# A two-attention layer on one core: second attention's queries one pair ahead instead of two, its key statistics a unit later, and the null score folded into the first attention's minimum

## The chip, the core and the metric

The kernel runs on one core of a Trainium2 chip. Its engines are named as the profile names them: PE (TensorE, matmul; PEld is its weight load), DVE (VectorE), ACT (ScalarE), POOL (GpSimd) and SP (SyncE, here only a DMA queue). The metric is the device time of one execution in microseconds (us).

## The reference, cut to what matters

```python
def _L0_cond_ref(x, attn_bias, mask, g_in, null_attn_bias, null_kv, Wq, Wkv, Wo, g_out):   # first attention
    xn = layernorm(x, g_in)                          # x: 4 x 256 x 128, 16 heads of 64
    q = (xn @ Wq)...transpose(0, 2, 1, 3) * scale
    k, v = split(xn @ Wkv)                           # one key/value head for all heads
    k = concat(null key, k); v = concat(null value, v)
    sim = einsum(q, k) + concat(null_attn_bias, attn_bias)     # 257 columns, the null one first
    sim = masked and causal sim
    out = softmax(sim) @ v
    return layernorm(out @ Wo, g_out)

def _L0_ffn_ref(hidden_states, w_q, w_k, w_v, w_o, g1, g2, w_gate, w1, w3, w2):            # second attention, experts
    xn = rms(hidden_states, g1)
    q, k, v = xn @ qgroup(w_q).T, xn @ qgroup(w_k).T, xn @ qgroup(w_v).T   # 8 heads, 2 key/value heads of 128
    k = qgroup(k); q = rope(q); k = rope(k); v = qgroup(repeat(v))
    o = softmax(causal(q @ k.T / sqrt(128))) @ v
    h = hidden_states + o @ qgroup(w_o).T
    ...                                              # top 2 of 8 experts, weights by qgroup too
```

`qgroup` rounds groups of 128 numbers to 16 levels: it needs the group's maximum and minimum first, then a short chain on these statistics.

## The kernel before, in words

Each engine has its own program, written out by hand; the order inside an engine is the order of the code, and the engines meet only through semaphores. So a waiting instruction holds all that stands behind it on its engine.

**First attention.** Eight pairs of heads (`hp`), each in four units (`u`): units 0 and 1 are the lower query blocks (256 keys), 2 and 3 the upper ones (128 keys), each for two batches. Per unit: PE makes scores (`scores`, L1294 and L1302); DVE adds bias and mask, writes the negated scores to `px` and takes their minimum in four instructions (`add`, L838; each is followed by a read of its accumulator), after L833 has put the null score in the last column of `px`; `rowmax` (L846) takes the lower of that minimum and the null score into `negm`; ACT exponentiates (`exps`, L500, waits for `negm`); DVE inverts the sums (`invert`, L851); POOL multiplies (`normalise`, L385); PE transposes (`turn`, L1320); the transposed blocks go from PSUM to `pt` by ACT (bank 4, L508) and DVE (bank 5, L859); PE mixes the values (`mix`, L1338); ACT copies every second unit's mix to `oT` (`mix_copy`, L518), which frees PSUM bank 6 for the next unit-0 mix. PE also makes the next pair's queries (`queries`, L1284), which ACT copies (`q_copy`, L525). The weight statistics of the second part are spread over DVE between the units of pairs 0 to 4 (`weight_step`).

In slot `u` the engines work on different units: scores of `u`, exponentials of `u-1`, transposes and their copies of `u-3`, mix copies of `u-4`. ACT's slot 3 holds the copies of unit 0's transposes, the next pair's first query copy, and the mix copy of the previous pair's unit 3.

**Second attention.** 16 units `n`, two for each of eight pairs of a head pair and a half of the tokens: even `n` is the lower block (256 keys), odd `n` the upper (128). For each pair the queries are made in four products (`queries_b`, L1466 and L1467, two matmuls each: plain and rotated weights, two heads), each multiplied by cosines or sines from PSUM to `qa` or `qb` on DVE (`rope_q`, L1021), and summed into `qrT` on POOL (`rope_sum`, L411). From the third pair on all four products go through PSUM bank 7, so a product waits until DVE has read the one before. Scores (`scores_b`, L1481, L1483) need both sums of their pair. DVE takes the maximum (`rowmax_b`, L1033), ACT exponentiates (L652), DVE inverts (`invert_b`, L1039), POOL normalises (`normalise_b`, L416), PE turns (L1496), ACT and DVE copy (L661, L1047), PE mixes (`mix_b`, L1515). In slot `n` PE issues: turn of `n-3`, first product, scores of `n`, second product, mix of `n-3`. DVE issues: copy of `n-3`, first `rope_q`, `rowmax_b(n)`, second `rope_q`, `invert_b(n-1)`, then a step from the table `between` or of the experts' weights. POOL issues `normalise_b(n-1)`, then `rope_sum`, and in three slots the rotation of keys (`rope_keys`, L441 to L447).

The steps in `between` quantise keys and values in four groups: `kv_max` (L972), `kv_min` (L976, then the chain `levels`, L875 to L882, seven small instructions that each wait for the one before), `kv_low` (L1004), `kv_ints` (L1008). The experts' weights have the same steps, with a chain in `levels_c` (L1079 to L1085) behind `min13` (L1061).

Of the kernel before, what the change touches and what calls it, by code (L numbers as in the profile page):

```python
# [22 lines left out]
P = 128  # L23
# [6 lines left out]
def build(nc, x, bias, cond, mask, g_in, null_bias, Wq, Wkv, Wo, g_out, w_q, w_k, w_v, w_o,  # L30
# [19 lines left out]
    with ctx:  # L50
# [42 lines left out]
        lowest = [sb(f"lowest{u}", [P, 4]) for u in range(4)]  # L93
# [82 lines left out]
        s_scored, s_added, s_max, s_exp = sem("scored"), sem("bias_added"), sem("max_taken"), sem("exp_done")  # L176
# [157 lines left out]
        def _(pool):  # L334
# [156 lines left out]
        def _(act):  # L491
# [179 lines left out]
            for n in range(UNITS_B):  # L671
# [100 lines left out]
        def _(dve):  # L772
# [53 lines left out]
            def add(hp, u):  # L826
                i, bh, W = unit(u)
                dve.wait_ge(s_scored, hp * 4 + u + 1)
                dve.wait_ge(ev(f"bias{i}_masked"), hp + 1)
                if hp:  # L830
                    dve.wait_ge(s_turn, hp * 4 + u - 3)

                dve.tensor_reduce(px[u][:, :, W].rearrange("p (h b) -> p b h", b=2), null_scores(hp, i, bh).unsqueeze(3), AX.X, ALU.max)  # L833
                k = u % 2
                for hd in range(2):
                    for b2 in range(2):
                        n = 2 * hd + b2
                        ins = dve.tensor_tensor_reduce(px[u][:, n, 0:W], ps[:, 2 * k + hd, b2 * W:(b2 + 1) * W], bias_sb[i][:, hd, :],  # L838
                                                       -1.0, -MASKED, ALU.add, ALU.min, lowest[u][:, n:n + 1])
# [292 lines left out]
            for n in range(UNITS_B):  # L1132
# [12 lines left out]
                if n == 8:  # L1145
                    max13(0)
# [572 lines left out]
```

## Time and profile before

| | us |
|---|---|
| median of 2 runs (437.14 and 440.27) | 438.71 |
| the profiled execution's own time | 439.11 |
| its span, first to last instruction | 437.4 |
| PE busy / share of the span | 361.1 / 83% |
| DVE busy | 315.4 / 72% |
| ACT busy | 233.9 / 53% |
| POOL busy | 168.5 / 39% |

The mean granted clock of TensorE is 0.956 of full speed. The first attention runs from about 24 to 149 us, the second from about 177 to 300 us, the experts to the end. Stage and row times below are from the start of the span; the profiled execution's time is 1.7 us over its span. PE is busy for most of the span, but not alone at its limit: in both attentions it stands still for a microsecond or several at fixed places of each pair.

### The profile page before, as it was taken

How to read it: one execution, taken by the hardware profiler on the slowest of the kernel's cores; microseconds unless marked ns; L12 is line 12 of the kernel's file. 1: busy time of each engine (PE TensorE's matmuls, PEld its weight loads, DVE VectorE, ACT ScalarE, POOL GpSimd, SP SyncE). 2: the span in 40 equal slices, each digit the busy share in tenths (PEclk: the TensorE clock that was granted, in tenths of full speed). 3: DMA queues.
4: the chain of work that ended last, by engine and by line, in shares of the span. 5: the costliest groups of instructions: out<-in, count | busy, mean ns of one | idle time of the engine just before them, and what ended most of it. 6: DMA issues, size and time to landing. Idle time of an engine off the chain costs nothing.

```text
span 437.4 us, 7584 instructions
## 1 busy us (share of the span) xinstructions
PE 361.1 (83%) x2626; PEld 288.1 (66%) x2626; DVE 315.4 (72%) x827; ACT 233.9 (53%) x722; POOL 168.5 (39%) x137
## 2 busy tenths in 40 slices
PE   1479688868988896375979859988988999999996
PEld 1257465645667784154857748877877878888885
DVE  3476998687554357799697877468959989986564
ACT  0347587758886335443664705475536524536431
POOL 4114645475444142546675568342350040130000
PEclk9998999999999996978898969999989999999999
DMA  5810011001100020000000001304102100000001
GB/s 125 249 42 21 25 43 33 30 28 42 42 17 1 1 84 0 1 2 0 0 1 0 1 1 43 85 1 126 44 1 85 43 1 0 1 1 1 2 9 40
DMA packets 20869, 13.93 MB, mean 32 GB/s; under 512 B 2392, under 2 KB 19936, under 8 KB 20832
## 3 DMA queue, kind: packets, MB, share of 16 engines
q1 hardware_dynamic: 16016, 10.25, 8.1%
q10 hardware_dynamic: 4816, 3.21, 2.5%
q8 instruction: 21, 0.34, 0.3%
q14 instruction: 16, 0.13, 0.1%
HBM read 12.92 MB, written 0.52 MB: 31 GB/s over the span
## 4 chain that ended last, share of the span: by engine, by line
PE 55%; DVE 25%; issue 6%; ACT 6%; POOL 4%; DMA 2%; SPq 1%; DVEq 0%; ACTq 0%
PE ps L1338 4%; PE ps L1320 4%; PE ps L1643 4%; PE ps L1635 4%; PE ps L1515 3%; PE ps L1481 3%; DVE px L838 3%; PE ps L1521 3%; PE ps L1302 3%; PE ps L1610 3%; PE ps L1614 3%; PE ps L1611 2%; PE ps L1615 2%; PE ps L1284 2%; POOL px L385 2%
## 5 line engine op out<-in xcount | busy, mean ns | idle before, releaser
L385 POOL TENSOR_TENSOR px<-px,rec 128x1024 f32<-128x1024 f32 (+1 forms) x32 | 52.0, 1626 | 65.2 <-DVE rec L851 65.2
L731 ACT ACTIVATE oT<-ps,weight_stat 128x512 f32<-128x512 f32 x56 | 38.3, 686 | 50.8 <-PE ps L1611 50.6
L500 ACT ACTIVATE px<-px,negm 128x129 f32<-128x129 f32 (+1 forms) x128 | 56.6, 448 | 11.1 <-DVE negm L846 10.9
L1208 DVE SCALAR_TENSOR_TENSOR oT<-ps,weight_stat,oT 128x512 f32<-128x512 f32 x56 | 41.6, 748 | 22.1 <-ACT oT L731 15.8
L416 POOL TENSOR_TENSOR px<-px,rec 128x1024 f32<-128x1024 f32 (+1 forms) x16 | 30.5, 1904 | 36.9 <-DVE rec L1039 36.9
L1338 PE MATMUL ps<-pt,v_sb 128*64 128x128 f32 x384 | 28.9, 287 | 15.1 <-DVE pt L859 9.7
L1338 PEld LDWEIGHTS ps<-pt,v_sb 128*64 128x64 f32 x384 | 21.3, 140 | 26.7 <-DVE pt L859 12.6
L838 DVE CUSTOM_DVE_ANT_0 px<-ps,bias 128x128 f32<-128x128 f32 (+1 forms) x128 | 37.8, 351 | 0.0
L859 DVE COPY pt<-ps 128x512 f32<-128x512 f32 x32 | 22.0, 688 | 19.5 <-PE ps L1320 19.5
L1320 PE MATMUL ps<-identf,px 128*128 128x128 f32 x192 | 27.4, 279 | 4.1 <-POOL px L385 4.1
L1481 PE MATMUL ps<-kT,qrT 128*128 128x128 f32 (+1 forms) x128 | 30.1, 358 | 0.3 <-ACT kT L633 0.3
L1320 PEld LDWEIGHTS ps<-identf,px 128*128 128x128 f32 x192 | 21.1, 140 | 12.9 <-issue 10.1
L1515 PE MATMUL ps<-pt,kv_sb 128*128 128x256 f32 x96 | 25.3, 401 | 2.9 <-ACT pt L661 1.8
L411 POOL TENSOR_TENSOR qrT<-qa,qb 128x512 f32<-128x512 f32 x16 | 21.2, 1328 | 13.6 <-DVE qb L1021 13.6
L1302 PE MATMUL ps<-kT,qT 64*128 64x256 f32 (+1 forms) x256 | 26.4, 327 | 0.0
L652 ACT ACTIVATE px<-ps,negm 128x256 f32<-128x256 f32 (+1 forms) x64 | 26.1, 439 | 0.0
L1481 PEld LDWEIGHTS ps<-kT,qrT 128*128 128x128 f32 x128 | 21.3, 201 | 5.6 <-issue 1.3
L500 ACT ACTIVATION_READ_ACCUMULATOR px<-px,negm 128x1 f32 x128 | 24.4, 191 | 0.0
L1284 PE MATMUL ps<-xnT,wq_p 128*128 128x512 f32 x32 | 19.3, 685 | 6.0 <-ACT xnT L494 5.8
L1033 DVE TENSOR_REDUCE negm<-ps 128x4 f32<-128x1024 f32 (+1 forms) x16 | 15.2, 953 | 10.9 <-PE ps L1483 10.9
L1515 PEld LDWEIGHTS ps<-pt,kv_sb 128*128 128x128 f32 x96 | 18.3, 197 | 7.0 <-ACT pt L661 2.3
L1302 PEld LDWEIGHTS ps<-kT,qT 64*128 64x128 f32 x256 | 21.0, 191 | 1.3
(237 smaller groups left out, 939.3 us busy)
## 6 DMA issues: line engine op xcount, KB each, us to landing
wraw<-in_L_ffn_w SPq DMA_DIRECT2D x12, 192.0 KB, 2.7
bias<-in_fside_16xSxS ACTq DMA_DIRECT2D x7, 256.0 KB, 2.6
bias<-in_fside_16xSxS ACTq DMA_DIRECT2D x7, 128.0 KB, 2.1
k_rot<-in_L_ffn_w SPq DMA_DIRECT2D x2, 448.0 KB, 3.3
kv_sb<-in_L_ffn_w SPq DMA_DIRECT2D x2, 448.0 KB, 3.6
kv_sb<-in_L_ffn_w SPq DMA_DIRECT2D x4, 192.0 KB, 3.0
x_sb<-in_x SPq DMA_DIRECT2D x2, 256.0 KB, 2.9
wq_full<-in_L_cond_Wq SPq DMA_DIRECT2D x1, 512.0 KB, 4.7
```

Source lines behind the costliest of these rows:

```text
L385: pool.tensor_tensor(px[u][:, :, 0:W], px[u][:, :, 0:W], rec[u][:].unsqueeze(2).to_broadcast([P, 4, W]), ALU.mult).then_inc(s_norm, 1)
L416: pool.tensor_tensor(px[u][:, :, 0:W], px[u][:, :, 0:W], rec[u][:].unsqueeze(2).to_broadcast([P, 4, W]), ALU.mult).then_inc(ev("normalised ...
L500: ins = act.activation(px[u][:, k, 0:W + 1], px[u][:, k, 0:W + 1], ACT.Exp, bias=negm[u][:, k:k + 1], scale=-1.0, accum_out=sums[u][:, k:k ...
L731: act.activation(gate[n % NBUF], ps[:, 2 * (n % 2), :], ACT.Silu, scale=st[n // (2 * FG) % 2][:, 2, s:s + 1]).then_inc(ev("gate_ready"), 1)
L838: ins = dve.tensor_tensor_reduce(px[u][:, n, 0:W], ps[:, 2 * k + hd, b2 * W:(b2 + 1) * W], bias_sb[i][:, hd, :], -1.0, -MASKED, ALU.add, A ...
L1208: dve.scalar_tensor_tensor(out=up[n % NBUF], in0=ps[:, 2 * (n % 2) + 1, :], scalar=st[n // (2 * FG) % 2][:, 2, FG + s:FG + s + 1], in1=gat ...
L1284: pe.matmul(ps[:, 7, :], wq_p[:], xnT[:, half * HALF:(half + 1) * HALF], start=True, stop=True).then_inc(s_q, 1)
L1302: ins = pe.matmul(ps[:, 2 * k + hd, b2 * W:(b2 + 1) * W], qT[r, t * P:(t + 1) * P], keys[r, b * N:b * N + W], start=False, stop=(b2 == 1), ...
L1320: ins = pe.transpose(ps[:, bank, (n % 4) * P:(n % 4 + 1) * P], px[u][:, hd * 2 + b2, jt * P:(jt + 1) * P], identf[:])
L1338: ins = pe.matmul(ps[hd * DH:(hd + 1) * DH, 6, at * P:(at + 1) * P], v_sb[:, t, :], pt[u % 2][:, blk(i, hd, b2, jt), :], start=(jt == 0), ...
L1481: pe.matmul(ps[:, bank, c0:c0 + W], qrT[n // 2 % 3][:, hd, t * P:(t + 1) * P], kT[:, kv, b * N:b * N + W], start=True, stop=False)
L1515: ins = pe.matmul(mixed[:, :, b2, :], kv_sb[:, t, KVH + kv, :], probs[:, :, b2, jt, :], start=(jt == 0), stop=(jt == i))
```

## The change

It has three parts.

1. **The null score as the start of the minimum (first attention).** The four instructions of `add` take the null score of their row as the initial value, a `[128, 1]` operand from `snull`, in place of the constant `-MASKED`, and write `negm` themselves. `rowmax` goes, 32 instructions; `exps` waits for `add`. L833 stands ahead of the wait for the scores.
2. **The mix copy earlier on ACT (first attention).** In each slot `mix_copy` stands ahead of the copy of the transposes and of `q_copy`.
3. **The second attention's order.** Slot `n` makes the queries of pair `n//2 + 1`, not `n//2 + 2`. Ahead of the loop PE makes four products, not eight, and DVE's four `rope_q` of pair 1, `kv_low(1, 0)` and `kv_ints(1, 0)` move into slots 0 and 1. The steps of `between`, those of the experts' first weights, ACT's scaling and POOL's key rotation each come one slot later. The loop's last queries stand in slot 13, not 11.

```diff
@@ exps: wait
-                act.wait_ge(s_max, hp * 4 + u + 1)
+                act.wait_ge(s_added, hp * 4 + u + 1)
@@ ACT, pair
                 for u in range(4):
+                    after(mix_copy, hp, u, 4)
                     after(turned_copy_a, hp, u, 3)
                     if u == 3 and not last:
                         q_copy(hp + 1, 0)
-                    after(mix_copy, hp, u, 4)
                     after(exps, hp, u, 1)
@@ DVE, add and rowmax
             def add(hp, u):
                 i, bh, W = unit(u)
+                if hp:
+                    dve.wait_ge(s_turn, hp * 4 + u - 3)
+                dve.tensor_reduce(px[u][:, :, W].rearrange("p (h b) -> p b h", b=2), null_scores(hp, i, bh).unsqueeze(3), AX.X, ALU.max)
                 dve.wait_ge(s_scored, hp * 4 + u + 1)
                 dve.wait_ge(ev(f"bias{i}_masked"), hp + 1)
-                if hp:
-                    dve.wait_ge(s_turn, hp * 4 + u - 3)
-
-                dve.tensor_reduce(px[u][:, :, W].rearrange("p (h b) -> p b h", b=2), null_scores(hp, i, bh).unsqueeze(3), AX.X, ALU.max)
...
                         ins = dve.tensor_tensor_reduce(px[u][:, n, 0:W], ps[:, 2 * k + hd, b2 * W:(b2 + 1) * W], bias_sb[i][:, hd, :],
-                                                       -1.0, -MASKED, ALU.add, ALU.min, lowest[u][:, n:n + 1])
+                                                       -1.0, snull[:, t, h:h + 1], ALU.add, ALU.min, negm[u][:, n:n + 1])
                 ins.then_inc(s_added, 1)
-
-            def rowmax(hp, u):
-
-                i, bh, W = unit(u)
-                dve.wait_ge(s_added, hp * 4 + u + 1)
-                dve.tensor_tensor(negm[u][:].rearrange("p (h b) -> p b h", b=2), lowest[u][:].rearrange("p (h b) -> p b h", b=2),
-                                  null_scores(hp, i, bh), ALU.min).then_inc(s_max, 1)
@@ POOL, second attention
             rope_keys(0, 0)
-            rope_sum(1, 0)
-            rope_sum(1, 1)
             for n in range(UNITS_B):
                 if n:
                     normalise_b(n - 1)
-                if n // 2 + 2 < 2 * PAIRS_B:
-                    rope_sum(n // 2 + 2, n % 2)
-                if n in (1, 5, 9):
+                if n // 2 + 1 < 2 * PAIRS_B:
+                    rope_sum(n // 2 + 1, n % 2)
+                if n in (2, 6, 10):
...
@@ DVE, second attention
             kv_max(1, 0, link)
             kv_min(1, 0, link)
-            for hd in range(2):
-                for k in range(2):
-                    rope_q(1, hd, k)
-            kv_low(1, 0, link)
-            kv_ints(1, 0, link)
...
-            between = {0: [(kv_max, 0, 1)], 1: [(kv_min, 0, 1)], 2: [(kv_low, 0, 1)], 3: [(kv_ints, 0, 1)], 4: [(kv_max, 1, 1)],
-                       5: [(kv_min, 1, 1)], 6: [(kv_low, 1, 1)], 7: [(kv_ints, 1, 1)],
-                       }
+            between = {0: [(kv_low, 1, 0), (kv_ints, 1, 0)], 1: [(kv_max, 0, 1)], 2: [(kv_min, 0, 1)], 3: [(kv_low, 0, 1)], 4: [(kv_ints, 0, 1)],
+                       5: [(kv_max, 1, 1)], 6: [(kv_min, 1, 1)], 7: [(kv_low, 1, 1)], 8: [(kv_ints, 1, 1)]}
...
@@ PE, second attention
-            for f in range(4):
+            for f in range(2):
                 for k in range(2):
-                    queries_b(f // 2, f % 2, k)
+                    queries_b(0, f, k)
             turn_keys(0, 0)
-            pe.wait_ge(ev("q_rotated"), 8)
...
-                more = n // 2 + 2 < 2 * PAIRS_B
+                more = n // 2 + 1 < 2 * PAIRS_B
                 if more:
-                    queries_b(n // 2 + 2, n % 2, 0)
+                    queries_b(n // 2 + 1, n % 2, 0)
                 scores_b(n)
                 if more:
-                    queries_b(n // 2 + 2, n % 2, 1)
+                    queries_b(n // 2 + 1, n % 2, 1)
+                if n == 3:
+                    pe.wait_ge(ev("q_rotated"), 8)
```

Where instructions move, the order on an engine is shown in rows of line, operation and names with buffer numbers. First ACT around slot 3 of a middle pair of the first attention, before and then now (`oT<-ps,vn_c` is the mix copy, `pt0<-ps` the copy of transposes, `qT<-ps` the query copy):

```order
L500 ACTIVATE px1,sums1<-px1,negm1 128x257 x4
L540 ACTIVATE wraw<-wraw,q_stat 128x128
L534 DMA bias1<-in_fside_16xSxS_0 128x2x256
L508 ACTIVATE pt0<-ps 128x512
L525 ACTIVATE qT<-ps 128x512
L518 ACTIVATE oT<-ps,vn_c 128x4x128
L500 ACTIVATE px2,sums2<-px2,negm2 128x129 x4
```

```order
L497 ACTIVATE px1,sums1<-px1,negm1 128x257 x4
L537 ACTIVATE wraw<-wraw,q_stat 128x128
L531 DMA bias1<-in_fside_16xSxS_0 128x2x256
L515 ACTIVATE oT<-ps,vn_c 128x4x128
L505 ACTIVATE pt0<-ps 128x512
L522 ACTIVATE qT<-ps 128x512
L497 ACTIVATE px2,sums2<-px2,negm2 128x129 x4
```

The mix copy has moved from behind the two other copies to ahead of them.

Then POOL in slots 3 to 5 of the second attention, before and then now. `px` rows are `normalise_b`, `qrT` rows are `rope_sum`; pair `p` lies in `qrT` number `p % 3`, so the scores of units 4 and 5 read `qrT2`, those of units 6 and 7 `qrT0`.

```order
L416 TENSOR_TENSOR px2<-px2,rec2 128x4x256
L411 TENSOR_TENSOR qrT0<-qa1,qb1 128x512
L416 TENSOR_TENSOR px3<-px3,rec3 128x4x128
L411 TENSOR_TENSOR qrT1<-qa0,qb0 128x512
L416 TENSOR_TENSOR px0<-px0,rec0 128x4x256
L411 TENSOR_TENSOR qrT1<-qa1,qb1 128x512
```

```order
L415 TENSOR_TENSOR px2<-px2,rec2 128x4x256
L410 TENSOR_TENSOR qrT2<-qa1,qb1 128x512
L415 TENSOR_TENSOR px3<-px3,rec3 128x4x128
L410 TENSOR_TENSOR qrT0<-qa0,qb0 128x512
L415 TENSOR_TENSOR px0<-px0,rec0 128x4x256
L410 TENSOR_TENSOR qrT0<-qa1,qb1 128x512
```

The instructions are the same, but the sum in an odd slot now makes the second half of the very pair that PE scores in the next slot; before, it made one that is read two slots later.

## Rows read from the trace of the kernel before

**Rows 1.** The second attention by stretch: engine busy time with instructions, granted clock, DMA.
```profile
206.00:268.00 62.00, 51.94 (x277) 43.14 (x276) 48.98 (x69) 32.79 (x125) 40.71 (x28) 0.88 0.01 2
```

**Rows 2.** Timeline, first attention, slot 3: start, duration, instruction, idle time before it.
```profile
119.23 0.66 PE L1338 MATMUL ps<-pt,v_sb 128*64 128x128 f32 x8
...
120.11 1.09 PE L1320 MATMUL ps<-identf,px 128*128 128x128 f32 x8 [0.22 <-POOL px L385]
...
121.24 0.60 ACT L508 ACTIVATE pt<-ps 128x512 f32<-128x512 f32 x1 [0.64 <-PE ps L1320]
121.24 0.69 DVE L859 COPY pt<-ps 128x512 f32<-128x512 f32 x1 [0.68 <-PE ps L1320]
...
122.21 0.69 ACT L518 ACTIVATE oT<-ps,vn_c 128x512 f32<-128x512 f32 x1
...
123.04 1.09 PE L1338 MATMUL ps<-pt,v_sb 128*64 128x128 f32 x16 [1.18 <-ACT oT L518]
```

**Rows 3.** All waits for one releaser: total us, times, longest.
```profile
PE ps L1338 <- ACT oT L518: 5.4, 5, 1.2
```

**Rows 4.** Groups of DVE instructions: busy us, mean ns of one, idle before.
```profile
L838 DVE CUSTOM_DVE_ANT_0 px<-ps,bias 128x256 f32<-128x256 f32 x64 | 23.2, 419 | 0.0
...
L846 DVE TENSOR_TENSOR negm<-lowest,snull 128x4 f32<-128x4 f32 x32 | 5.0, 156 | 0.0
...
L1021 DVE SCALAR_TENSOR_TENSOR qa<-ps,q_stat,cs_feat 128x512 f32<-128x512 f32 x16 | 11.9, 745 | 5.3 <-PE ps L1467 5.3
...
L1126 DVE TENSOR_TENSOR y_sb<-ps,y_sb 128x512 f32<-128x512 f32 x2 | 1.3, 674 | 0.0
```

**Rows 5.** Timeline, second attention, slots 4 and 5 up to slot 6.
```profile
214.87 0.67 PE L1481 MATMUL ps<-kT,qrT 128*128 128x256 f32 x2
...
217.26 1.23 DVE L1033 TENSOR_REDUCE negm<-ps 128x4 f32<-128x1024 f32 x1 [1.47 <-PE ps L1483]
...
221.50 0.68 DVE L1033 TENSOR_REDUCE negm<-ps 128x4 f32<-128x512 f32 x1
...
222.42 0.75 DVE L1021 SCALAR_TENSOR_TENSOR qb<-ps,sq_swap,cs_feat 128x512 f32<-128x512 f32 x1 [0.23 <-PE ps L1467]
...
223.33 1.90 POOL L416 TENSOR_TENSOR px<-px,rec 128x1024 f32<-128x1024 f32 x1 [1.75 <-DVE rec L1039]
...
224.85 0.59 PE L1481 MATMUL ps<-kT,qrT 128*128 128x256 f32 x2
...
225.19 1.27 POOL L411 TENSOR_TENSOR qrT<-qa,qb 128x512 f32<-128x512 f32 x1
```

**Rows 6.** Timeline: start and end of the statistics chain, and PE behind it.
```profile
223.17 1.19 DVE L976 TENSOR_REDUCE kv_stat<-kv_sb 128x8 f32<-128x1024 f32 x1
...
229.10 0.17 DVE L882 TENSOR_SCALAR kv_stat<-kv_stat 128x8 f32<-128x8 f32 x1
...
230.59 0.50 PE L1466 MATMUL ps<-x_hi,wqrT 128*128 128x512 f32 x1 [3.46 <-DVE qa L1021]
```

**Rows 7.** The same chain of the experts' weights: its first and last instruction.
```profile
249.01 1.99 DVE L1061 TENSOR_REDUCE weight_stat<-wraw 128x14 f32<-128x1792 f32 x1
...
255.15 1.11 DVE L1085 TENSOR_SCALAR weight_stat<-weight_stat 128x14 f32<-128x14 f32 x1
```

**Rows 8.** A normalisation on POOL beside a DVE instruction with two inputs in SBUF.
```profile
237.99 2.79 POOL L416 TENSOR_TENSOR px<-px,rec 128x1024 f32<-128x1024 f32 x1 [2.34 <-DVE rec L1039]
```

**Rows 9.** The start of the scores of units 0, 2 and 14.
```profile
190.48 0.64 PE L1481 MATMUL ps<-kT,qrT 128*128 128x256 f32 x2
...
199.20 0.59 PE L1481 MATMUL ps<-kT,qrT 128*128 128x256 f32 x2
...
278.77 0.60 PE L1481 MATMUL ps<-kT,qrT 128*128 128x256 f32 x2
```

**Rows 10.** DVE's first `rope_q` of pair 1, behind the first chain.
```profile
185.67 0.75 DVE L1021 SCALAR_TENSOR_TENSOR qa<-ps,q_stat,cs_feat 128x512 f32<-128x512 f32 x1
```

**Rows 11.** PE's waits for DVE to free bank 7, over the kernel: total us, times, longest.
```profile
PE ps L1466 <- DVE qa L1021: 20.2, 9, 5.4
```

More of the change, by code:

```diff
@@ L92, in build @@
         negm = [sb(f"negm{u}", [P, 4]) for u in range(4)]
-        lowest = [sb(f"lowest{u}", [P, 4]) for u in range(4)]
         sums = [sb(f"sums{u}", [P, 4]) for u in range(4)]
@@ L175, in build @@
         s_q, s_qev = sem("q_product"), sem("q_copied")
-        s_scored, s_added, s_max, s_exp = sem("scored"), sem("bias_added"), sem("max_taken"), sem("exp_done")
+        s_scored, s_added, s_exp = sem("scored"), sem("bias_added"), sem("exp_done")
         s_rec, s_norm, s_turn = sem("sum_inverted"), sem("probs_normalised"), sem("probs_turned")
@@ L468, in _ @@
                     normalise_b(n - 1)
-                if n // 2 + 2 < 2 * PAIRS_B:
-                    rope_sum(n // 2 + 2, n % 2)
-                if n in (1, 5, 9):
-                    rope_keys(*{1: (1, 0), 5: (0, 1), 9: (1, 1)}[n])
-                if n == 10:
+                if n // 2 + 1 < 2 * PAIRS_B:
+                    rope_sum(n // 2 + 1, n % 2)
+                if n in (2, 6, 10):
+                    rope_keys(*{2: (1, 0), 6: (0, 1), 10: (1, 1)}[n])
+                if n == 11:
                     scale13(0)
@@ L675, in _ @@
                     mix_copy_b(n - 4)
-                if n in (2, 6):
-                    scale_kv(n // 6, 1)
+                if n in (3, 7):
+                    scale_kv(n // 7, 1)
                 if n:
                     exps_b(n - 1)
-                if n in (0, 4, 8):
-                    dequantise_kv(*{0: (1, 0), 4: (0, 1), 8: (1, 1)}[n])
+                if n in (1, 5, 9):
+                    dequantise_kv(*{1: (1, 0), 5: (0, 1), 9: (1, 1)}[n])
                 if n in (3, 7, 11):
@@ L827, in add @@
                 i, bh, W = unit(u)
-                dve.wait_ge(s_scored, hp * 4 + u + 1)
-                dve.wait_ge(ev(f"bias{i}_masked"), hp + 1)
                 if hp:
@@ L833, in add @@
                 dve.tensor_reduce(px[u][:, :, W].rearrange("p (h b) -> p b h", b=2), null_scores(hp, i, bh).unsqueeze(3), AX.X, ALU.max)
+                dve.wait_ge(s_scored, hp * 4 + u + 1)
+                dve.wait_ge(ev(f"bias{i}_masked"), hp + 1)
                 k = u % 2
@@ L867, in pair @@
                     after(invert, hp, u, 1)
-                    rowmax(hp, u)
                     if u == 0 and hp == 0:
@@ L1134, in _ @@
                     turned_copy_b(n - 3)
-                more = n // 2 + 2 < 2 * PAIRS_B
+                more = n // 2 + 1 < 2 * PAIRS_B
                 if more:
-                    rope_q(n // 2 + 2, n % 2, 0)
+                    rope_q(n // 2 + 1, n % 2, 0)
                 rowmax_b(n)
                 if more:
-                    rope_q(n // 2 + 2, n % 2, 1)
+                    rope_q(n // 2 + 1, n % 2, 1)
                 if n:
@@ L1144, in _ @@
                     work(a, b, link)
-                if n == 8:
+                if n == 9:
                     max13(0)
-                if n == 9:
+                if n == 10:
                     min13(0)
                     levels_c(0, slice(0, 2 * FG))
-                if n == 11:
+                if n == 12:
                     low13(0)
-                if n == 12:
+                if n == 13:
                     ints13(0)
@@ L1537, in _ @@
                     turn_b(n - 3)
-                more = n // 2 + 2 < 2 * PAIRS_B
+                more = n // 2 + 1 < 2 * PAIRS_B
                 if more:
-                    queries_b(n // 2 + 2, n % 2, 0)
+                    queries_b(n // 2 + 1, n % 2, 0)
                 scores_b(n)
                 if more:
-                    queries_b(n // 2 + 2, n % 2, 1)
+                    queries_b(n // 2 + 1, n % 2, 1)
+                if n == 3:
+                    pe.wait_ge(ev("q_rotated"), 8)
                 if n >= 3:
```

1 line of the change is left out of this document (added).

## The prediction

> **What bounds the kernel now.** I read the chain of waits first, then the table of waits, then the timeline at the places named there. In both attentions PE carries most of the chain, with hand-overs to DVE, POOL and ACT at fixed places of each pair; between 206 and 268 us PE is busy 51.9 of 62 us at a mean granted clock of 0.88, DVE 49.0, POOL 40.7 [rows 1]. So a change is worth what it does to these hand-overs. The largest sum in the table of waits is PE at a query product, 20.2 us in nine waits, all for DVE to free bank 7 [rows 11]. In the first attention PE's mix waits 5.4 us in five waits for ACT's mix copy [rows 3].
>
> **First attention, the mix copy.** In slot 3 the turn of unit 0 starts at 120.11 on PE, and both of its copies start at 121.24; DVE's is done at 121.93. But the mix starts at 123.04, because ACT first copies the transposes, then the queries, and only at 122.21 the old mix, which PE had finished at 119.89 [rows 2]. With the mix copy ahead, ACT can do it in the gap of 0.64 us before 121.24 [rows 2], and what is late next is DVE's copy: 121.93 plus the 0.14 us that PE took behind ACT's end (122.90 to 123.04), so about 122.05. That is 1.0 us, in five pairs [rows 3]: **-5.0 us**. The other pairs wait for DVE's copy, and gain nothing there. The gain is kept: behind the mix stand PE's own products and turns, whose inputs were ready before.
>
> **First attention, the null score.** `rowmax` goes: 32 instructions of 156 ns [rows 4], 5.0 us of DVE. In return 128 instructions read a `[128, 1]` operand. No row shows this instruction with one. The nearest are of the same kind, one PSUM and one SBUF input at 512 columns: 745 ns with such an operand, 674 without [rows 4]. So 0.07 us each, 0.28 us a unit, against 0.16 saved by the removal and up to 0.15 by L833, which may now run during the wait. Bounds: nothing and twice that; I take 0.07. On the path the two don't meet evenly: POOL's normalisation, for which PE waits at 120.11, starts behind `add` and `invert` and did so before `rowmax` too. So that path gets 0.28 - 0.15 = about 0.1 us a pair, 0.9 over seven, and two pairs with weight steps, where DVE sets the pace, about 0.2 more each: **+1.4 us**. First attention in all: -3.6 us, with bounds of -7 (operand free) and 0 (operand twice as dear).
>
> Here a rule of the Trainium skill is to be weighed. DVE read PSUM, a SBUF tensor and such an operand in L1021 while POOL was busy two thirds of the time, and the sixteen average 745 ns with no sign of a wait [rows 1, 4]. The Trainium skill (SBUF — State Buffer, SBUF: two separate sides) says that a DVE instruction "with two SBUF inputs" and a GpSimd one exclude each other for their whole length. If the operand counted as the second input, the new `add` would stand behind POOL; by the row it does not.
>
> **Second attention, what one pair ahead means.** Take slots 4 to 6 [rows 5]. The scores of unit 4 start at 214.87, those of unit 6 at 224.85: 10.0 us, and PE is never far from busy. In slot 5 DVE writes the last product to `qb` at 222.42, POOL normalises unit 4 from 223.33 and only then sums, from 225.19 to 226.46. Before, nobody needed that sum until unit 8. After the change it is the second half of the queries of unit 6, whose scores began at 224.85. So PE will wait there, in each pair, for a path through DVE and POOL. Its length, from the start of an even unit's scores, all from [rows 5] unless said:
> - scores to `rowmax_b`, 217.26 - 214.87 = 2.4; `rowmax_b` 1.15 (1.23 less the overlap of about 0.08 with the next), `rope_q` 0.67, `invert_b` 0.1: **4.3 us**;
> - the step from `between`, 1.2 us for one on a group of keys (as L976 [rows 6]);
> - slot 5: the `pt` copy 0.62, `rope_q` 0.65, odd `rowmax_b` 0.6, `rope_q` 0.67, `invert_b` 0.1: **2.6 us**;
> - POOL: 0.2 to start, 1.9 and 1.27, hand-over to PE: **3.3 us**.
>
> Together 11.4 us where PE's own work is 10.0. Slots 4 and 5, and 8 and 9, are of this kind.
>
> **The statistics chain.** It takes 223.17 to 229.27, 6.1 us, for work of small tiles, and DVE holds PE's next product until 230.59 [rows 6]. It now comes one slot later, in an even slot, behind the shorter normalisation of an odd unit, which is about 0.8 us shorter; as the chain keeps step with POOL's instructions I take 5.3 us. It doesn't shorten the path above, it lies on it, ahead of the `pt` copy: 4.3 + 5.3 + 2.6 + 3.3, and 0.3 because I let PE's product behind such a stop come at the lower clock, and 0.9 because `kv_low`, with two inputs in SBUF, runs beside the normalisation, which then takes 2.8 instead of 1.9 [rows 8]: 16.7 us, for slots 2 and 3 and slots 6 and 7. The chain of the experts' weights, 249.01 to 256.26, 7.3 us [rows 7], less the same 0.8 gives 4.3 + 6.4 + 2.6 + 3.3 + 0.3 = 16.9 for slots 10 and 11. Slots 12 and 13 had no queries and now have: with `low13` (2.0 us, as L1061 [rows 7]) and a normalisation stretched by 1.7 beside `ints13`, 13.9 us. From unit 2 to unit 14 that is 2 x 11.4 + 2 x 16.7 + 16.9 + 13.9 = 87.0 us, where it was 278.77 - 199.20 = 79.6 [rows 9]: **+7.4 us**.
>
> **Its start.** DVE's first chain ends at 185.67 in both [rows 10]. Before, DVE then went on with pair 1, and PE had four products ahead of the keys' turn; the scores of unit 0 began at 190.48 [rows 9]. Now the turn of the keys comes first and I put these scores at 187.7, 2.8 us earlier. But DVE idles until they are there (to 190.5, part of it at half clock), then does `rowmax_b` 1.15, `rope_q` 0.67, `kv_low` and `kv_ints` 2 x 1.2 and about 0.6 for POOL beside them, and slot 1's 0.65, 0.6, 0.67 and 0.1: 197.4. POOL's 3.3 (a little more, for ACT's exponentials are done) and hand-overs give 201.1 for the scores of unit 2, against 199.20 [rows 9]: **+1.9 us**. The 2.8 us are given back because work that stood in DVE's free time now stands behind the first scores.
>
> **The sum.** -3.6 + 7.4 + 1.9 = +5.7 us. The profiled execution took 439.11, so 444.8; it lies 0.4 over the median of 438.71, so against that **444.5 us**, 1.3% slower. The end of the second attention and the experts keep their order. The loads issued on SP wait for the keys' turn of slot 11 and for `ints13`; they move with them, far ahead of their use.
>
> **Rivals.**
> - *A. The sum comes early enough (not slower).* If DVE's odd slots run ahead of PE, the sum is there when PE is and the second attention costs 2 us instead of 9.3: 437.5. It decides at the sum's end against the next even scores: for it, they miss by only 1.6 us in slot 5; against it, the miss is there with DVE free, and each chain makes it worse [rows 5, 6]. 17%.
> - *B. The stops cost clock (slower by over 2%).* PE's mean granted clock is 0.88 here [rows 1]: part of the time it ran at the lower of its two levels (1.2 instead of 2.4 GHz), as behind the stop of 3.46 us. If the new waits of 1.5 us a pair keep it down, the even scores, 2.2 us, take 4.3 in some pairs, and they lie on the path: three to four times 1.5 us, so 450.5. It decides by whether the granted clock of 206 to 268 falls under 0.8. 17%.
> - *C. The operand makes `add` exclude POOL.* By the row of L1021 it does not; if it did, 32 bursts of which some 40% meet one of POOL's 1.9 us, half of it each, are 10 to 12 us, most of it on the path: 454. The rule behind it is the one above, of the Trainium skill (SBUF — State Buffer, SBUF: two separate sides). 4%.
> - *D. The operand is free (-7 in the first attention), and the 2.8 us of the earlier start are kept with nothing lost behind it*: 439.1 - 9.8 = 429.3. That is where "over 2% faster" would lie. 3%.
>
> My forecast 57%, with its own range of 440.5 to 448.5; 2% for the rest.
>
> **Range and chances.** The range reaches into A and B: 438 to 452 us. What a measurement of this kernel can tell from no change is about 2%, that is 429.9 to 447.5. Over 2% faster: D and a little, 3%. Over 2% slower: B nearly whole, C, and the upper part of my own case (12%): 32%. Within: 65%.
>
> **What the profile after would show.** First attention: no waits of PE's mix for ACT's mix copy; `add` at 0.49 us for 256 columns, not 0.42; the stage 3 to 4 us shorter. Second attention: new waits of PE's scores for POOL's `qrT`, seven of them, 1 to 2 us each; the waits at PE's products for `qa` still there, three of 3 to 4 us; unit 0's scores 2 to 3 us earlier than 190.48 less what the first attention gained, and units 2 and 14 later by 2 and 9 us against the stage's start. I am wrong if POOL's sums of odd slots end before PE's turn of `n-3` does, or if the chain, in its new slot, comes out far under 5.3 us.

## The result, and the profile after

The changed kernel takes 455.13 us (median of 11 runs, 452.58 to 458.02) against 438.68 for the kernel before on the same chip (10 runs): ratio 1.0372, 95% interval [1.0338, 1.0406]. That is 3.7% slower, where 1.3% was forecast, and outside the range. The profiled execution took 456.69 us with a span of 454.9. Of the runs below one execution (450.29 us, in the run with only the queries one pair ahead) was in a slower state of the core; it is in that run's median of 444.87 (444.28 without it), and in no ratio.

The second attention's first product starts at 176.30 us, before at 176.51, and the loss lies behind it. (In the six runs below that leave the first attention untouched this product starts anywhere from 174.5 to 177.2 us, so this row does not size the first attention; the runs of each part do.) PE's rows of after at which the scores of units 0, 2, 4, 6 and 14 start (start, duration, instruction, idle before), with the product ahead of unit 2 and a later piece of unit 14, answer to [rows 9]:

```profile
187.25 1.19 PE L1464 MATMUL ps<-kT,qrT 128*128 128x256 f32 x2
...
198.65 0.80 PE L1449 MATMUL ps<-x_hi,wqT 128*128 128x512 f32 x1 [4.44 <-DVE qb L1010]
...
201.92 1.22 PE L1464 MATMUL ps<-kT,qrT 128*128 128x256 f32 x2 [2.05 <-POOL qrT L410]
...
222.42 0.60 PE L1464 MATMUL ps<-kT,qrT 128*128 128x256 f32 x2
...
234.00 0.70 PE L1464 MATMUL ps<-kT,qrT 128*128 128x256 f32 x2 [1.49 <-POOL qrT L410]
...
295.97 0.70 PE L1464 MATMUL ps<-kT,qrT 128*128 128x256 f32 x2 [1.94 <-POOL qrT L410]
...
297.42 1.16 PE L1464 MATMUL ps<-kT,qrT 128*128 128x256 f32 x2
```

From one even unit's scores to the next, in us, by the traces:

| units | before | forecast | after |
|---|---|---|---|
| first product to 2 | 22.7 | 24.6 | 25.6 |
| 2 to 4 (chain) | 15.7 | 16.7 | 20.5 |
| 4 to 6 | 10.0 | 11.4 | 11.6 |
| 6 to 8 (chain) | 15.1 | 16.7 | 18.3 |
| 8 to 10 | 10.8 | 11.4 | 11.7 |
| 10 to 12 (chain of the experts) | 16.8 | 16.9 | 17.5 |
| 12 to 14 | 11.3 | 13.9 | 14.6 |
| 14 to the experts' first turn | 21.6 | 21.6 | 23.3 |

The pairs without a chain (4 to 6, 8 to 10) came within 0.3 us of the forecast; those with the key statistics' chain did not. The stretches of the second attention in the profile after (its second row answers to [rows 1]; the columns are the same; the first row of the kernel before follows):

```profile
177.00:206.00 29.00, 16.01 (x55) 10.17 (x55) 17.88 (x24) 10.30 (x39) 11.69 (x9) 0.68 0.00 1
206.00:268.00 62.00, 45.85 (x241) 36.84 (x240) 43.99 (x62) 30.86 (x118) 32.88 (x24) 0.90 0.00 1
```
```profile
177.00:206.00 29.00, 16.42 (x67) 10.44 (x67) 26.99 (x37) 12.83 (x47) 18.16 (x15) 0.85 0.01 1
```

and PE's largest waits over the kernel (total us, times, longest), answering to [rows 3] and [rows 11]:

```profile
PE ps L1449 <- DVE qa L1010: 18.2, 6, 5.7
...
PE ps L1464 <- POOL qrT L410: 8.0, 5, 2.1
PE ps L1321 <- DVE pt L849: 6.9, 9, 1.6
PE ps L1435 <- POOL k_rot L446: 6.1, 1, 6.1
```

PE's mix no longer waits for ACT's mix copy. The wait for POOL's sum is new, as is one of 6.1 us for the first turn of the keys, which now stands ahead of most products. PE stands still for the sum five times, not seven: ahead of units 4 and 12 its own work behind the chain's stop ends no earlier than the sum.

**A chain pair, row by row.** From the scores of unit 2 (201.92) to those of unit 4 (222.42) the timeline after shows:

```profile
204.11 1.17 PE L1464 MATMUL ps<-kT,qrT 128*128 128x256 f32 x2
...
206.49 1.23 DVE L1022 TENSOR_REDUCE negm<-ps 128x4 f32<-128x1024 f32 x1 [5.83 <-PE ps L1466]
...
208.37 1.19 DVE L965 TENSOR_REDUCE kv_stat<-kv_sb 128x8 f32<-128x1024 f32 x1
...
209.54 1.27 POOL L410 TENSOR_TENSOR qrT<-qa,qb 128x512 f32<-128x512 f32 x1
...
209.59 1.23 DVE L864 TENSOR_TENSOR kv_stat<-kv_stat 128x8 f32<-128x8 f32 x1
...
210.76 1.27 POOL L440 TENSOR_TENSOR k_rot<-kv_sb,cs_tok 128x512 f32<-128x512 f32 x1
210.86 1.19 DVE L865 TENSOR_SCALAR kv_stat<-kv_stat 128x8 f32<-128x8 f32 x1
211.98 1.41 POOL L443 TENSOR_TENSOR wq_full<-kv_sb,cs_tok 128x256 f32<-128x256 f32 x2
212.09 0.20 DVE L866 RECIPROCAL kv_stat<-kv_stat 128x8 f32<-128x8 f32 x1
...
213.45 0.17 DVE L870 TENSOR_SCALAR kv_stat<-kv_stat 128x8 f32<-128x8 f32 x1
213.47 1.28 POOL L446 TENSOR_TENSOR k_rot<-k_rot,wq_full 128x512 f32<-128x512 f32 x1
213.66 1.11 DVE L871 TENSOR_SCALAR kv_stat<-kv_stat 128x8 f32<-128x8 f32 x1
...
216.08 0.79 PE L1449 MATMUL ps<-x_hi,wqrT 128*128 128x512 f32 x1 [5.65 <-DVE qa L1010]
...
217.10 3.62 PE L1498 MATMUL ps<-pt,kv_sb 128*128 128x256 f32 x8
217.34 0.75 DVE L1010 SCALAR_TENSOR_TENSOR qb<-ps,sq_swap,cs_feat 128x512 f32<-128x512 f32 x1 [0.72 <-PE ps L1450]
218.00 0.17 DVE L1028 RECIPROCAL rec<-sums 128x4 f32<-128x4 f32 x1
...
218.25 2.79 POOL L415 TENSOR_TENSOR px<-px,rec 128x1024 f32<-128x1024 f32 x1 [3.51 <-DVE rec L1028]
...
221.00 1.27 POOL L410 TENSOR_TENSOR qrT<-qa,qb 128x512 f32<-128x512 f32 x1
```

The order is the one that the prediction laid out. Its lengths are not:
- scores to `rowmax_b`: 4.6 us instead of 2.4. Each of the four pieces of `scores_b(2)` takes 1.2 us, at half the clock, behind PE's stops of 4.44 and 2.05 us; with these stops partly filled the four take 0.65 to 0.7 (see the run on the clock).
- the chain, 208.37 to 214.77: 6.4 us instead of 5.3. POOL's normalisation is indeed shorter (1.05 us against 1.9). But steps of the chain end one by one with the POOL instructions beside them (L864 at 210.82, L410 at 210.81; L865 at 212.05, L440 at 212.03; L871 at 214.77, L446 at 214.75). Before, the first step behind the `kv_min` reduction ended with the normalisation, and the last began just ahead of the rotation's last instruction and took 0.17 us; now the normalisation is over as that first step starts, and the last step meets that instruction. One POOL instruction less at the front, one more at the end.
- the odd slot's DVE work, 214.8 to 218.2: 3.4 instead of 2.6; PE's product behind the stop takes 0.79 and 0.63 us instead of 0.50 and 0.40, and `qb` waits 0.72 for it.

2.2 + 1.1 + 0.8, less the 0.3 that the prediction had set aside for the clock, is the 3.8 us between 16.7 and 20.5. In the second chain pair the scores ran at full clock, the chain and the odd slot came out the same, and it took 18.3, 1.6 more than forecast.

### The profile page after: what moved, and what is told of

It is laid out like the page before. It is cut to its first block, busy times and chain, and to the rows that moved or that the text cites. A ratio compares the mean times of both kernels' runs of the same rounds, so it can differ in the third digit from the quotient of the medians.

```text
span 454.9 us, 7550 instructions
## 1 busy us (share of the span) xinstructions
PE 367.9 (81%) x2626; PEld 290.8 (64%) x2626; DVE 319.7 (70%) x795; ACT 234.3 (51%) x722; POOL 168.6 (37%) x137
## 4 chain that ended last, share of the span: by engine, by line
PE 45%; DVE 18%; POOL 16%; issue 12%; ACT 4%; DMA 1%; SPq 1%; DVEq 0%; POOLq 0%; ACTq 0%
POOL px L415 5%; POOL qrT L410 4%; DVE px L835 4%; PE ps L1627 4%; PE ps L1303 4%; PE ps L1321 4%; PE ps L1619 3%; PE ps L1285 3%; PE ps L1594 3%; PE ps L1464 2%; PE ps L1598 2%; POOL px L384 2%; PE ps L1267 2%; PE ps L1595 2%; PE ps L1599 2%
## 5 line engine op out<-in xcount | busy, mean ns | idle before, releaser
L835 DVE CUSTOM_DVE_ANT_0 px<-ps,bias,snull 128x128 f32<-128x128 f32 (+1 forms) x128 | 45.6, 411 | 5.0 <-PE ps L1285 4.4
L1464 PE MATMUL ps<-kT,qrT 128*128 128x128 f32 (+1 forms) x128 | 34.8, 397 | 8.0 <-POOL qrT L410 8.0
L1464 PEld LDWEIGHTS ps<-kT,qrT 128*128 128x128 f32 x128 | 22.2, 212 | 16.3 <-POOL qrT L410 10.7
L1303 PEld LDWEIGHTS ps<-identf,px 128*128 128x128 f32 x192 | 22.0, 145 | 14.5 <-issue 11.1
L1498 PE MATMUL ps<-pt,kv_sb 128*128 128x256 f32 x96 | 28.1, 437 | 2.8 <-ACT pt L658 1.9
L410 POOL TENSOR_TENSOR qrT<-qa,qb 128x512 f32<-128x512 f32 x16 | 21.2, 1326 | 16.1 <-DVE qb L1010 16.1
L658 ACT ACTIVATE pt<-ps 128x512 f32<-128x512 f32 x12 | 7.2, 596 | 37.5 <-PE ps L1479 37.5
L1498 PEld LDWEIGHTS ps<-pt,kv_sb 128*128 128x128 f32 x96 | 21.2, 225 | 8.1 <-ACT pt L658 2.3
L1267 PE MATMUL ps<-xnT,wq_p 128*128 128x512 f32 x32 | 20.3, 720 | 4.3 <-ACT xnT L491 4.2
```

The lines of the kernel that those rows point to most:

```text
L410: pool.tensor_tensor(qrT[p % 3][:, hd, :], qa[f % 2][:], qb[f % 2][:], ALU.add).then_inc(ev("q_summed"), 1)
L1303: ins = pe.transpose(ps[:, bank, (n % 4) * P:(n % 4 + 1) * P], px[u][:, hd * 2 + b2, jt * P:(jt + 1) * P], identf[:])
L1464: pe.matmul(ps[:, bank, c0:c0 + W], qrT[n // 2 % 3][:, hd, t * P:(t + 1) * P], kT[:, kv, b * N:b * N + W], start=True, stop=False)
L1498: ins = pe.matmul(mixed[:, :, b2, :], kv_sb[:, t, KVH + kv, :], probs[:, :, b2, jt, :], start=(jt == 0), stop=(jt == i))
```

## The experiments

All ratios stand against the kernel before in the same rounds. A difference in us behind a ratio is what the ratio is over or under 1, times 438.2 us.

**Each part alone.** The second attention's whole change on the kernel before:

```diff
-                more = n // 2 + 2 < 2 * PAIRS_B
+                more = n // 2 + 1 < 2 * PAIRS_B
...
-                if n in (2, 6):
-                    scale_kv(n // 6, 1)
+                if n in (3, 7):
+                    scale_kv(n // 7, 1)
```

> The whole change of the second attention on the kernel before, first attention untouched. If the first attention's two edits brought nothing net (its last product ends within 0.2 us of before in the changed kernel) and all of the 16.4 us is the second attention's, this run gives 454 to 457 us against 438.7 (ratio 1.035 to 1.042). If the first attention's gain is real but was eaten by the clock or by a knock-on (my prediction's -3.6 us), this one comes out slower than the changed kernel, near 458 to 460. The theory of the clock says scores of unit 0 and 2 again at half clock (four pieces of 1.07 us and more); the theory of the wait for queries says scores of unit 4, 8, 12 some 4 us later after their predecessors than before, whatever the clock.

455.63 us, ratio 1.0416 [1.0368, 1.0464], +18.2 us. The second attention is the whole loss, and about twice the 9.3 us of my sum.

The mix copy alone (`mix_copy` ahead of `turned_copy_a` in ACT's loop):

> The copy of the mixed heads ahead of the copy of the turned probabilities in the first attention, alone. My prediction: five pairs at 1.0 us each earlier, -5.0 us: 433.7 (ratio 0.989). The rival (the time saved at PE's wait is given back in the same pair at the wait for the turned copy, which now comes later by the length of the mix copy): -0 to -2 us, 437 to 439. The granted clock of the first attention (0.99 before, 0.97 changed) says whether PE lost it through this edit.

434.61 us, ratio 0.9937 [0.9907, 0.9967], -2.8 us: between the -5.0 of my prediction and the 0 to -2 of the rival. Over 24 to 149 us PE's idle time at the mix fell from 15.1 to 11.0 us, the group of the kernel with the copy early first, the kernel before second:

```profile
L1338 PE MATMUL ps<-pt,v_sb 128*64 128x128 f32 x384 | 28.9, 287 | 11.0 <-DVE pt L859 5.7 <-issue 4.4 <-ACT pt L508 0.8
```
```profile
L1338 PE MATMUL ps<-pt,v_sb 128*64 128x128 f32 x380 | 28.7, 287 | 15.1 <-DVE pt L859 9.7 <-ACT oT L518 5.4
```

That is 4.1 us, not 5.0: in five mixes PE now waits 0.2 us for ACT's copy of the probabilities, which comes later. And PE lost 1.7 us at 97 us, at the lower clock, behind a stop of 2.2 us that the kernel before has too; the same three instructions in the run and in the kernel before:

```profile
96.01 1.10 PE L1338 MATMUL ps<-pt,v_sb 128*64 128x128 f32 x16 [2.21 <-issue]
97.04 2.08 PE L1284 MATMUL ps<-xnT,wq_p 128*128 128x512 f32 x2
98.91 1.76 PE L1320 MATMUL ps<-identf,px 128*128 128x128 f32 x8
```
```profile
95.77 1.09 PE L1338 MATMUL ps<-pt,v_sb 128*64 128x128 f32 x16 [2.21 <-DVE pt L859]
96.79 1.12 PE L1284 MATMUL ps<-xnT,wq_p 128*128 128x512 f32 x2
97.75 1.04 PE L1320 MATMUL ps<-identf,px 128*128 128x128 f32 x8
```

The null score alone, and the operand alone:

```diff
-  -1.0, -MASKED, ALU.add, ALU.min, lowest[u][:, n:n + 1])
+  -1.0, snull[:, t, h:h + 1], ALU.add, ALU.min, negm[u][:, n:n + 1])
```

(the second run writes `lowest`, and keeps `rowmax`).

> The null score as initial value of the minimum alone, the second minimum left out, the null scores' own maximum ahead of the wait for the scores. My prediction: +1.4 us, 440.1 (ratio 1.003). If the operand's 60 ns on each of 128 instructions all lay on the path it would be +7.7 less 32 small minimums at 0.1 to 0.2 us (-3.2 to -6.4): +1.3 to +4.5. If DVE is not what bounds those pairs: within 0.5 us of before.

> The same result as before: the null score is the initial value, and the second minimum stays (it changes nothing then). It is the cost of the operand alone: 128 instructions 60 ns longer, 7.7 us of DVE time in all. If DVE sets the end of each unit of the first attention, +5 to +8 us (444 to 446.5); if DVE is covered by PE and ScalarE most of the time, under +2 us. The difference to the run without the second minimum is what leaving that out gives back.

440.20 us, 1.0046 [1.0024, 1.0067], +2.0 us; and 442.44 us, 1.0104 [1.0069, 1.0139], +4.6 us. So the operand costs 4.6 us of its 7.7 us of DVE time, a little under the 5 to 8 expected if DVE set every unit's end. Leaving `rowmax` out, with L833 ahead of the wait (only the first run has that too), gives 2.6 back. The size of one operand was well placed, 60 ns for 70; rows of after, answering to [rows 4]:

```profile
L835 DVE CUSTOM_DVE_ANT_0 px<-ps,bias,snull 128x256 f32<-128x256 f32 x64 | 27.1, 479 | 5.0 <-PE ps L1285 4.4 <-POOL bias L379 0.6
L835 DVE CUSTOM_DVE_ANT_0 px<-ps,bias,snull 128x128 f32<-128x128 f32 x64 | 18.5, 343 | 0.0
```

The three parts sum to 18.2 - 2.8 + 2.0 = 17.4 us, against 16.3 for all together.

**The two halves of the second attention's change.** Statistics, key rotation and ScalarE's steps one slot later, queries still two pairs ahead; and queries one pair ahead, all else in its old slot:

```diff
+  between = {1: [(kv_max, 0, 1)], 2: [(kv_min, 0, 1)], ...}      # the first run
```
```diff
-  rope_q(n // 2 + 2, n % 2, 0)
+  rope_q(n // 2 + 1, n % 2, 0)                                   # the second run
```

> Queries stay two pairs ahead; the key statistics, the keys' rotation, the two steps on ScalarE and the experts' first statistics steps come one slot later, as in the changed kernel. Theory 1 (the loss comes from queries one pair ahead; a chain one slot later has the same slack as before): within 2 us of before, 437 to 441. Theory 2 (the chain now stands between an even unit's maximum and its sums, ahead of ScalarE's exponentials of the even unit, and costs PE by itself): two chain pairs at 3 to 4 us each, 444 to 447.

> Queries one pair ahead; all statistics steps in their old slots. Theory 1: nearly all of the 17 to 18 us, 452 to 456. Theory 3 (the two parts multiply: the chain only lies on the path because it stands in an even slot, behind the first half of the queries and ahead of the second; in the odd slot it runs in the shadow of the sum on GpSimd and of the next scores): about two chains of 6 us less than the whole change, some 443 to 447.

440.81 us, 1.0074 [1.0049, 1.0099], +3.2 us; and 444.87 us, 1.015 [1.0109, 1.019], +6.6 us. The first lies at the upper end of theory 1's range, the second inside theory 3's. The whole costs 18.2, so 8.4 us belong to neither alone, as theory 3 has it.

The two runs are not quite the whole, though: `kv_low(1, 0)` and `kv_ints(1, 0)`, which the whole change moves into slot 0, stand ahead of the loop in both. From the first product to unit 2's scores it takes 22.7 and 23.1 us in the two runs and 25.3 in the whole; that part, some 2 of the 8.4 us, can't be told apart from this third move. The rest lies in the two pairs with the key statistics' chain: 17.2 and 17.2 us with the late chain, 14.8 and 14.2 with one pair ahead, and 20.4 and 18.6 with both, where the two effects added would give 16.3 in each.

In the second run the same chain stands in the odd slot 1, and its middle runs while PE computes the scores of unit 2; PE does not wait for its end:

```profile
196.39 1.19 DVE L874 TENSOR_SCALAR kv_stat<-kv_stat 128x8 f32<-128x8 f32 x1
...
197.61 1.22 PE L1476 MATMUL ps<-kT,qrT 128*128 128x256 f32 x2 [2.54 <-POOL qrT L411]
...
200.22 0.17 DVE L880 TENSOR_SCALAR kv_stat<-kv_stat 128x8 f32<-128x8 f32 x1
...
212.44 0.70 PE L1476 MATMUL ps<-kT,qrT 128*128 128x256 f32 x2 [1.95 <-POOL qrT L411]
```

From unit 2 to 4 it takes 14.8 us, less than the 15.7 before, though unit 2's scores ran at half the clock here too; in the whole change, 20.4. What this run loses stands in PE's seven waits for the sum, 12.7 us in all.

**What the scores wait for.** POOL's two instructions of a slot exchanged, on the whole change:

```diff
+                if n // 2 + 1 < 2 * PAIRS_B:
+                    rope_sum(n // 2 + 1, n % 2)
                 if n:
                     normalise_b(n - 1)
-                if n // 2 + 1 < 2 * PAIRS_B:
-                    rope_sum(n // 2 + 1, n % 2)
```

> The whole change of the second attention, but in each slot GpSimd sums the queries ahead of normalising the unit before. Each odd slot's sum then starts when the last rotated product is there and not behind 1.9 to 2.8 us of normalisation: by the timeline of the changed kernel the sum ahead of unit 4 would start at about 218.1 instead of 221.00, so 2.9 us, the others 1.5 to 2.5, in seven pairs: 13 us if nothing is late next, 441 to 444; if the odd unit's turn, which waits for that normalisation, becomes late instead, half of it, 447 to 450. If the sum on GpSimd isn't what the scores wait for: no change, 455.

449.40 us, 1.0264 [1.0226, 1.0301], +11.6 us: 6.6 of the 18.2 are gone, and with them every wait of scores for `qrT`. The two pairs without a chain are back at 10.0 and 9.9 us, from 11.7 and 11.6. The total lies in the second of the expected ranges, but not for its reason: in PE's table of waits no turn of the second attention waits for POOL. The chain pairs still take 19.1 and 17.0 instead of 20.4 and 18.6, and what they gained is about what their chain lost: its first step now starts 0.1 us ahead of the normalisation and takes 0.17 us instead of 1.23, and the whole chain 5.2 us instead of 6.4. In these pairs the sum is early, and PE comes late by itself: behind its stop for the chain it has its own product, a mix, the keys' turn, unit 1's turn and one more product to do before unit 4's scores.

```profile
208.40 0.17 DVE L873 TENSOR_TENSOR kv_stat<-kv_stat 128x8 f32<-128x8 f32 x1
...
208.50 1.04 POOL L416 TENSOR_TENSOR px<-px,rec 128x512 f32<-128x512 f32 x1
...
213.67 0.79 PE L1458 MATMUL ps<-x_hi,wqrT 128*128 128x512 f32 x1 [4.42 <-DVE qa L1019]
...
215.75 2.24 POOL L411 TENSOR_TENSOR qrT<-qa,qb 128x512 f32<-128x512 f32 x1 [2.27 <-DVE qb L1019]
...
219.85 0.67 PE L1473 MATMUL ps<-kT,qrT 128*128 128x256 f32 x2
```

ScalarE's scaling of the keys behind the exponentials instead of ahead:

```diff
-                if n in (3, 7):
-                    scale_kv(n // 7, 1)
                 if n:
                     exps_b(n - 1)
+                if n in (3, 7):
+                    scale_kv(n // 7, 1)
```

> The whole change of the second attention, with ScalarE's scaling of the key group behind the exponentials of the unit before it instead of ahead of them. In the changed kernel the exponentials of units 2 and 6 start some 7 us after their maximum, because that scaling waits for the statistics chain. If this is what makes the chain and the one-pair lead multiply, the two chain pairs fall from 20.5 and 18.3 us by 3 us each and the time to about 449. If it is DVE's own order (the rotations of the next slot and the reciprocal stand behind the chain anyway): within 1 us of 455.

456.38 us, 1.0408 [1.0372, 1.0445]: no change. The exponentials of unit 2 start at 207.77 instead of 213.25, but the reciprocal that needs them stands behind the chain on DVE: 216.75 here, 216.57 there. So ScalarE's wait for the chain, which looks like the culprit in the timeline, costs nothing that can be measured. The run with the scaling late, then the one without:

```profile
207.77 0.47 ACT L650 ACTIVATE px<-ps,negm 128x256 f32<-128x256 f32 x1
...
216.75 0.17 DVE L1037 RECIPROCAL rec<-sums 128x4 f32<-128x4 f32 x1
```
```profile
213.25 0.45 ACT L650 ACTIVATE px<-ps,negm 128x256 f32<-128x256 f32 x1
...
216.57 0.17 DVE L1037 RECIPROCAL rec<-sums 128x4 f32<-128x4 f32 x1
```

**The clock.** 20 idle matmuls in PE's stops, on the whole change of the second attention:

```diff
+            def filler(count):
+                for _ in range(count):
+                    pe.matmul(ps[:, 3, :], identf[:], woT[:, 0:4, :], start=True, stop=True)
```

> The whole change of the second attention, plus 20 matmuls with no use (512 columns, identity by the output weights, into bank 3, never read) in PE's long stops: 4 ahead of the first keys' turn, 3 and 1 ahead of unit 2's products and scores, 4 in each of slots 3, 7 and 11. The result is the same. Theory of the clock: the scores of units 0 and 2 come at 0.54 to 0.6 us a piece instead of 1.07 to 1.2, the mix behind the stops at half its time, the granted clock of 177 to 206 us rises from 0.71 to over 0.95, and the time falls by 5 to 7 us, to 449 to 451. If the clock only shows the stops and costs nothing on the path: 455 or more. If the filler itself is late for what waits: slower than 456.

452.49 us, 1.0332 [1.03, 1.0365], +14.5 us, so 3.7 less, where 5 to 7 were expected. The granted clock of 177 to 206 us is 0.94 instead of 0.71 (stretch of this run, then of the one without):

```profile
177.00:206.00 29.00, 21.84 (x93) 13.62 (x93) 20.18 (x28) 9.52 (x35) 13.41 (x11) 0.94 0.00 1
```
```profile
177.00:206.00 29.00, 16.38 (x58) 10.58 (x57) 17.72 (x24) 9.15 (x35) 11.69 (x9) 0.71 0.00 1
```

Unit 2's scores start with 0.70 us for two matmuls instead of 1.22, and 2 to 4 takes 17.8 us instead of 20.4. Three of unit 0's four stayed at 1.2; 2.7 us of stop were left ahead of the turn. This run has a granted clock of 0.98 from 206 to 282 us, and still loses 14.5 us; so the clock that this run gave back is a fifth of the loss, and unit 0's is not in it.

**A version that uses this.** Queries one pair ahead, statistics in their old slots, the sum ahead of the normalisation, the mix copy early; the same with idle matmuls in two stops; and, for comparison, the kernel before with only the mix copy and the sum moved:

> A version from what the runs show: queries one pair ahead with all statistics steps in their old slots, GpSimd's sum ahead of its normalisation, and the mix copy ahead of the probabilities' copy in the first attention. From the one-ahead run alone (444.9): its seven waits for the sum are 12.7 us, and if the sum first takes them away as in the whole change it saves some 6 to 9 us there, and the mix copy 3 us more: 433 to 436, against 434.6 for the mix copy alone. If the odd units' turn becomes late instead: 438 to 441.

> The version before, plus 6 idle matmuls of 512 columns in PE's stop of 6.1 us ahead of the first keys' turn and 2 in the one ahead of the products of slot 2. If the scores of unit 0 came at half the clock because the 4 idle matmuls of the earlier run left 2.7 us of stop behind them, they now take 0.6 us a piece and the time falls by 2 to 3 us against that version; if those scores don't lie on the path, or the filler comes late for the turn, it stays or rises by up to 1.

> The kernel before, still two pairs ahead, with the mix copy early and GpSimd's sum ahead of its normalisation. Nobody waits for these sums, so they can only push the normalisation and the turn behind it: 1.27 us later in each slot where the rotated product is late, so 435 to 440, not better than the mix copy alone (434.6).

433.45 us, 0.9881 [0.9858, 0.9904]; 432.25 us, 0.9859 [0.9821, 0.9896]; 434.49 us, 0.9904 [0.9876, 0.9932]. All are faster than both kernels, than the one before by about 1%, with intervals clear of 1 but within the 2% that I take as no change. The first lies in its expected range, the third 0.5 us under its own. They don't differ clearly from each other, nor from the mix copy alone (434.61 us, 0.9937): it may be all of the gain. In the first of them PE's scores wait 0.62 us at most for the sum. It differs from the third only in the lead, so with the sum first and the statistics in their old slots one pair ahead costs nothing that can be seen. With idle matmuls unit 0's scores come at 0.67 us a piece and unit 2's start 19.2 us behind the first product instead of 21.1, but the granted clock of 206 to 282 us is 0.91 instead of 0.96 and most of it is given back: 1.2 us by the medians, within the noise, where 2 to 3 were expected.

## Why the prediction was wrong, by its steps

- **First attention, -3.6.** Measured by the parts: -2.8 + 2.0 = -0.8 us. The mix copy was over-sized (5.0, measured 2.8): the wait for ACT's other copy was overlooked, and a stop came out with less clock. The null score was slightly under-sized (1.4, measured 2.0 [1.1, 2.9]). The operand's 60 ns confirms the choice of [rows 4]. Here the new `add` reads `bias` and `snull` from SBUF beside POOL and shows no doubled times (the longest of 128 took 486 ns), so rival C falls. The rule in the Trainium skill (SBUF — State Buffer, SBUF: two separate sides) on two SBUF inputs does not count such a `[128, 1]` operand as one, by these rows.
- **The pairs without a chain, 11.4 us.** Right to 0.3 us (11.6 and 11.7). The path through `normalise_b` and `rope_sum` is what the scores wait for there: with the exchange on POOL the waits are gone and the pairs take 10.0 and 9.9. Rival A, that the sum comes early enough, falls.
- **The chain pairs, 16.7 us.** This is the step that failed: 20.5 and 18.3, so 5.4 us of the miss. Two terms of that sum were mis-sized. The chain, "I take 5.3 us", came out at 6.4 in both: the sentence took the 0.8 us of a shorter POOL instruction as saved, but the chain keeps step with POOL's instructions one by one, and a shorter one moved it into the next. The clock, for which I had put 0.3 us a pair, took 2.2 at the scores of the first pair and up to 0.8 in the odd slot of each. The Trainium skill (GPSIMD Engine Reference, Key points) says that DVE instructions in a 2-port mode or with two SBUF inputs contend with GpSimd's. The rows of L864, which has two SBUF inputs, agree: 1.23 us, to the end of POOL's L410. L865 and L871 have one, and no row shows their mode; they took 1.1 to 1.2 us, and L870, which started 20 ns ahead of POOL's L446, 0.17. The reciprocal L866, with one input, took 0.20 beside POOL's L443.
- **The start, +1.9.** 2.9 by the traces. The turn of the keys, the products and four score pieces behind the stop of 6.1 us ran at half the clock, and `rowmax_b(0)` began 1.2 us later behind the first product than I had put it. The 2.8 us of earlier start (3.0 by the traces) were given back, as argued; rival D falls.
- **"The end of the second attention and the experts keep their order."** They do, but in the profiled execution 1.7 us more were lost behind unit 14, and the experts gave 1.5 back. Both are clock, by the rows: unit 14's later score pieces took 1.16 us instead of 0.65, and in the run of the second attention alone, where they took 0.65, nothing was lost there; and the experts' stretch 318 to 330 us, at 0.86 of the clock before, ran at 1.00 in its new place (337 to 349 us). The prediction had no term for either.
- **Rival B** named a mechanism that is real, with a deciding row that was wrong: the granted clock of 206 to 268 didn't fall (0.88 to 0.90), but that of 177 to 206 did (0.85 to 0.68), and that of 268 to 300 (1.00 to 0.84). The scores of units 0, 2 and 14 ran at half the clock, three units, as it had put it. Its example, the stop of 3.46 us in the kernel before, shows the lower clock with a delay: the product right behind took 0.50 us, but the turn after that 1.91 instead of 1.04. Its 450.5 for the total was nearer than my forecast, but its mechanism, by the run with idle matmuls, is about 4 us of 18.
- **The two moves together.** The prediction did put the late chain and the late sum on one path, so their interplay was in its sum, too small by the terms above. What it did not price is each move alone: two pairs ahead, the late chain costs 3.2; in its old slot, one pair ahead costs 6.6; together 18.2.

By the traces the profiled execution lost 17.5 us against 5.7 forecast. The 11.8 us between them are 3.4 in the first attention, 1.0 at the start, 5.4 in the two key chain pairs, 1.8 in the other four pairs and 1.7 behind unit 14, less the experts' 1.5.

## What to carry to other kernels

When a lead between two engines is shortened, look at what stands between the last producer and the consumer on every engine of the path, and reorder there first: here one exchange on GpSimd was worth 6.6 us, and with it and the statistics left in their old slots the shorter lead cost nothing measurable. Two moves that both spend the same slack must be costed together, not added. A stop of PE can cost its own length and then the work behind it at half the clock (behind 4.44 and 2.05 us of stops ahead of unit 2, and behind 1.94 ahead of unit 14, but not behind 1.49 ahead of unit 6), so the path behind each long new stop is to be priced at the lower clock in the sum, not only as a rival. And before a gain is put down to the last of several edits, the cheapest edit alone is to be measured: here the mix copy gave as much as any combination, within the noise.

## What the runs showed of the hardware

- A `[128, 1]` operand in place of a constant makes this two-input DVE reduction 60 ns longer, at 128 and at 256 columns alike (283 to 343, 419 to 479 ns).
- DVE's TENSOR_TENSOR and TENSOR_SCALAR steps on eight columns take 0.17 us where they start just ahead of a POOL instruction (L870 in the chain above), and up to 1.1 to 1.2 us where they start just behind one, ending 10 to 20 ns after it. A RECIPROCAL of that size beside POOL took 0.20 us. So one chain, a reduction and seven small steps, took 5.2, 6.1 or 6.4 us, by how it met POOL's instructions.
- The same stop of 2.21 us ahead of the same mix was followed by full clock in one kernel and by half clock in another (2.08 and 1.76 us for work of 1.12 and 1.04). The length of a stop alone doesn't tell which.
